# More chunks fetched by matrix products, two tiles to a slot, ahead of the late sum

## The chip, the cores and the metric

One core of one Trainium2 chip runs the whole kernel. The metric is the device time of one execution in microseconds (us); the time of the kernel before is the median of three runs. Engines: PE is TensorE (PEld its weight loads), DVE is VectorE, ACT is ScalarE, POOL is GpSimd, SP is SyncE, which here only issues DMAs.

## The reference

One layer of a graph network on N = 6250 nodes of 64 features with E = 200000 edges, float32, sorted by destination. Cut to what matters:

```
xs    = x[src]                                     # one row of x per edge
deg_w = max(seg(edge_weights), 1); deg_c = max(seg(1), 1)
gcn   = seg(edge_weights / sqrt(deg_w[src]*deg_w[dst]) * xs) @ Wgcn + bgcn
sage  = x @ Wsage_s + seg(xs) / deg_c @ Wsage_n + bsage
agg_w = seg(edge_weights * xs)
gin   = ((1 + gin_eps) * x + agg_w) @ Wgin + bgin
gconv = x @ Wgc1 + agg_w @ Wgc2 + bgc
eop   = seg(edge_weights * relu(xs + edge_attr)) @ Wedge + bedge
out   = layernorm(x + sum_k weights[k] * ops[k])
```

`seg` sums over the edges that end in a node. So every edge needs the row of its source node (a gather), a sum with its attribute row, a relu, and four sums per destination.

## The kernel before

The edges lie in 196 chunks of 1024 (`CHUNKS`), a chunk being 8 tiles of 128 edges. Sorted destinations make a chunk touch a window of at most 40 nodes, so its sums are one group of 8 matmuls of 128x128 by 128x120 (`segment_sums`, L1262): features against a one-hot of the destination, plain, weighted, and weighted with the source's root. VectorE makes the hots (`window_hots` L1071, `weigh` L1077), ScalarE the relu (L652), and VectorE adds the product into `sums` four chunks later (`add`, L1066).

The rows of the sources come in three ways:

- **Early chunks** (`EARLY` = 14): GpSimd gathers rows of x by indirect DMA, 8 to a chunk (`gather_early`, L528), while the degrees are still computed. `PACED` holds the gathers of later early chunks behind VectorE's degree loop (`weight_done`, L552). `HEAD` = 3 chunks are fetched ahead of a wait on the flipped indices. The root of the source's degree is made by matmuls (L1315) and four more VectorE operations.
- **Picked chunks** (`PICKED` = 22): no gather. A key of each source is broadcast over the partitions (`key_all`, L470); ScalarE turns it into a one-hot over nodes (`hot_nodes`: 7 squares L686 and a relu L689 for two tiles), TensorE multiplies the hot with the node table, split into a high and a low part, 7 x 2 matmuls to a tile (`pick_tile`, L1283, 128x128 by 128x462), and VectorE keeps one of 7 columns (`pick`: product L991, sum L995). Half a chunk is a unit; `unit_features`, `unit_product` and `add_unit` do for a unit what a late chunk has done to it (L1071, L1009 to L1012, L1077, L677, L1262 out of `early`, L1066).
- **Late chunks** (the other 160, `LATE`): GpSimd gathers rows of the node table, stored in DRAM once the degrees are known, by 8 indirect DMAs of 128 rows to a chunk (L562), into a ring of four chunks (`feat[:, u]`). The gather of a chunk waits for the sum of the chunk four before it (`chunk_product`, L559).

Order of the work. GpSimd's order is: early gathers, then a wait for the stored table (L554), then all late gathers. The other engines walk the late chunks: the early steps (late chunk u and early chunk u in one slot; in the last step two slots had no early chunk), then 11 turns of 12 slots, a slot being one late chunk. Two picked chunks lie in a turn, so one in 6 slots; the 8 tiles of a chunk go into the slots r = 0 to 5 as 1, 1, 2, 1, 1, 2 (`tiles_of`). In a slot TensorE does the late sum first, then the slot's tiles (`turn` at L1295), and VectorE does the late chunk first, then takes the tiles of the slot before it (`turn` at L1024). ScalarE makes four pairs of hots in 6 slots. Then `PLAIN` = 3 steps of 4 late chunks without fetched tiles follow. SP's queue loads the attributes of two late chunks at a time (L423), the keys of two chunks at a time (L470), the attributes of a picked chunk (L477), and, once all tiles are fetched, the two rows of degrees spread over 64 partitions each (L485), ahead of the last attribute loads.

The end: once all sums are added, ScalarE straightens and VectorE scales the sums (L717, L1145), TensorE multiplies them with the mixed weights (L1344, L1345), and seven groups are normalised and stored.

Of the kernel before, what the change touches and what calls it, by code (L numbers as in the profile page):

```python
# [33 lines left out]
P = 128  # L34
N, D = 6250, 64
# [10 lines left out]
EARLY = 14  # L46
PICKED = 22
HEAD = 3
PACED = 3
# [24 lines left out]
SLOTS = 6  # L74
# [5 lines left out]
PLAIN = 3  # L80
ROUND = 1.5 * 2.0 ** 23
assert CHUNKS == STEPS * UNROLL and 0 < EARLY % UNROLL < UNROLL and ACCS == UNROLL == LAG and NT >= WINDOW and NT % GROUP == 0 and 2 * PAD > WINDOW
# [5 lines left out]
def build(nc, x, src, dst, edge_attr, edge_weight, mix, Wgcn, bgcn, Wsage_s, Wsage_n, bsage,  # L88
          gin_eps, Wgin, bgin, Wgc1, Wgc2, bgc, Wedge, bedge, out):
    ctx = ExitStack()  # L90
    with ctx:
# [102 lines left out]
        e_key = sb("e_key", [P, PICKED, TILES])  # L194
        e_digit = scratch[:, 0:PICKED * TILES]
# [41 lines left out]
        rows_sb = sb("rows_sb", [NT, 2, P])  # L237
# [79 lines left out]
        key_ready, key_stored, key_loaded = sem("key_ready"), sem("key_stored"), sem("key_loaded")  # L317
# [3 lines left out]
        attr_g_loaded = sem("attr_g_loaded")  # L321
# [16 lines left out]

        def tiles_of(r):

            return (((0, 0),), ((0, 1),), ((0, 2), (0, 3)), ((1, 0),), ((1, 1),), ((1, 2), (1, 3)))[r]

        HOT_BLOCKS = {0: (0, 0), 2: (0, 1), 3: (1, 0), 5: (1, 1)}
# [54 lines left out]
        def _(sp):  # L398
# [19 lines left out]
            with sp.Fori(0, n_pass) as v:  # L418
# [45 lines left out]
                with sp.Fori(0, ROUNDS) as s:  # L464
# [22 lines left out]
                load_attributes(LATE_STEPS - 1, 0)  # L487
                load_last()
# [79 lines left out]
        def _(act):  # L568
# [78 lines left out]
            with act.Fori(0, n_pass) as v:  # L647
# [31 lines left out]
                def hot_nodes(s, n, keys, half, pair):  # L679
# [3 lines left out]
                    act.wait_ge(key_loaded, (v * ROUNDS + s + 1) * 16)  # L683
                    act.wait_ge(picked, made * 2 + 2)
                    for a in range(SPLIT):
                        last = nc.scalar.activation(to[:, :, a], keys[:, tile:tile + 2], ACT.Square, bias=minus_ids[:, a:a + 1])  # L686
# [4 lines left out]
                def turn(s, begun=True):  # L691
                    for m in range(TURN_CHUNKS * SLOTS):
                        c, r = s * TURN_CHUNKS + m // SLOTS, m % SLOTS
                        if r in HOT_BLOCKS:
                            half, pair = HOT_BLOCKS[r]
                            hot_nodes(s, 2 * c + half, keys_of[m // SLOTS], half, pair)
# [3 lines left out]
                        if r == 3:  # L700
                            relu_unit(2 * c, 0)
# [4 lines left out]
                early_step(EARLY_STEPS - 1, EARLY % UNROLL, following=False)  # L706
# [30 lines left out]
        def _(dve):  # L737
# [177 lines left out]
            key_flat = e_key[:, :, :].rearrange("p c j -> p (c j)")  # L915
# [453 lines left out]
```

## Time and profile before

| what | value |
|---|---|
| median of 3 runs | 1819.29 us (1818.75 to 1819.44) |
| the profiled execution | 1820.44 us, its span 1818.6 us |
| mean granted TensorE clock | 0.854 of full speed |
| busy, share of the span | PE 66%, PEld 60%, DVE 53%, ACT 40%, POOL 74% |
| indirect gathers of late chunks | 1280, mean 958 ns, 0.3 us between two |
| software DMA queue, hardware DMA queue | 15.9% and 12.5% of 16 engines' span |

The span runs from the first to the last instruction. A timeline row has the start, the busy time, the engine, the line of the kernel with its operation, how often, and in brackets how long the engine sat idle before it and what ended that. Issuing a DMA, branches and register work are not counted as busy.

### The profile page before, as it was taken

How to read it: one execution, taken by the hardware profiler on the slowest of the kernel's cores; microseconds unless marked ns; L12 is line 12 of the kernel's file. 1: busy time of each engine (PE TensorE's matmuls, PEld its weight loads, DVE VectorE, ACT ScalarE, POOL GpSimd, SP SyncE). 2: the span in 40 equal slices, each digit the busy share in tenths (PEclk: the TensorE clock that was granted, in tenths of full speed). 3: DMA queues.
4: the chain of work that ended last, by engine and by line, in shares of the span. 5: the costliest groups of instructions: out<-in, count | busy, mean ns of one | idle time of the engine just before them, and what ended most of it. 6: DMA issues, size and time to landing. Idle time of an engine off the chain costs nothing.

```text
span 1818.6 us, 23032 instructions
## 1 busy us (share of the span) xinstructions
PE 1194.6 (66%) x6229; PEld 1084.4 (60%) x6229; DVE 956.8 (53%) x2582; ACT 719.2 (40%) x1181; POOL 1340.1 (74%) x1410
## 2 busy tenths in 40 slices
PE   2007687676768676767777777767677767775246
PEld 1006687666657666766666666667666756675246
DVE  6995777544545444444444444454545454545226
ACT  4994334333343434343434242424343434341004
POOL 7777777777777777777777777777777777777770
PEclk9999967788988898889888889898988898888657
DMA  6112444322222223222222222222222222222521
GB/s 115 24 25 63 154 125 119 98 51 69 69 57 65 56 68 69 57 66 66 57 69 63 57 69 57 74 58 57 69 63 57 69 60 71 57 57 62 110 52 38
DMA packets 81254, 124.63 MB, mean 69 GB/s; under 512 B 28855, under 2 KB 30630, under 8 KB 80008
## 3 DMA queue, kind: packets, MB, share of 16 engines
q0 software_dynamic: 44544, 48.32, 15.9%
q1 hardware_dynamic: 34966, 74.37, 12.5%
q10 hardware_dynamic: 1650, 1.04, 0.3%
q14 instruction: 79, 0.65, 0.1%
q8 instruction: 15, 0.25, 0.1%
HBM read 120.23 MB, written 3.40 MB: 68 GB/s over the span
## 4 chain that ended last, share of the span: by engine, by line
POOL 67%; issue 23%; DVE 4%; PE 3%; DMA 2%; POOLq 1%; SPq 0%; DVEq 0%
POOL ring L562 64%; POOL early_x L528 3%; DVE early L873 2%; DMA ring<-node_table,e_src 2%; PE psum L1262 1%; PE psum L1344 1%; PE psum L1345 1%; DMA sums<-in_dst 0%; PE psum L1283 0%; POOLq L559 0%; DVE ring L1077 0%; DVE sums L1066 0%; DVE e_dst L786 0%; POOLq L560 0%; DVE least L762 0%
## 5 line engine op out<-in xcount | busy, mean ns | idle before, releaser
L562 POOL DMA_INDIRECT ring<-node_table,e_src x1280 | 1226.8, 958 | 392.4 <-issue 390.9
L1262 PE MATMUL psum<-ring 128*128 128x120 f32 x2560 | 450.9, 349 | 438.8 <-DVE ring L1077 438.8
L1262 PEld LDWEIGHTS psum<-ring 128*128 128x128 f32 x2560 | 416.8, 255 | 483.7 <-DVE ring L1077 388.7
L1283 PE MATMUL psum<-table_hi,node_hot 128*128 128x462 f32 x1232 | 500.3, 406 | 0.0
L1283 PE MATMUL psum<-table_lo,node_hot 128*128 128x462 f32 x1232 | 479.5, 389 | 0.0
L652 ACT ACTIVATE ring<-attr 128x512 f32<-128x512 f32 x160 | 101.1, 632 | 796.6 <-DVE attr L956 796.6
L953 DVE TENSOR_TENSOR psum<-e_w,ring 128x8 f32<-128x8 f32 x160 | 30.3, 189 | 704.8 <-DMA ring<-node_table,e_src 704.8
L1283 PEld LDWEIGHTS psum<-table_hi,node_hot 128*128 128x128 f32 x1232 | 254.5, 207 | 27.8
L1283 PEld LDWEIGHTS psum<-table_lo,node_hot 128*128 128x128 f32 x1232 | 251.2, 204 | 27.6
L686 ACT ACTIVATE node_hot<-early,minus_ids 128x256 fp32r<-128x256 f16 x616 | 254.7, 497 | 1.4 <-DMA early<-key_rows 1.4
L689 ACT ACTIVATE node_hot<-node_hot,ones 128x1792 fp32r<-128x1792 f32 x88 | 157.7, 1792 | 2.9
L1077 DVE TENSOR_TENSOR ring<-ring,psum 128x320 f32<-128x320 f32 x320 | 141.7, 484 | 5.0
L1066 DVE TENSOR_TENSOR sums<-sums,psum 64x40 f32 (+1 forms) x654 | 128.6, 197 | 26.0 <-PE psum L1262 10.1
L528 POOL DMA_INDIRECT early_x<-in_x,early_idx x112 | 108.5, 969 | 42.7 <-issue 37.5
L1262 PE MATMUL psum<-early 128*128 128x120 f32 x576 | 92.4, 320 | 29.3 <-ACT early L672 29.3
L995 DVE TENSOR_REDUCE early<-early 128x65 f32<-128x455 f32 x176 | 108.3, 626 | 4.6
L956 DVE TENSOR_TENSOR attr<-attr,ring 128x512 f32<-128x512 f32 x160 | 110.1, 688 | 0.0
L1262 PEld LDWEIGHTS psum<-early 128*128 128x128 f32 x576 | 89.0, 231 | 33.9 <-ACT early L672 32.0
L991 DVE TENSOR_TENSOR early<-psum,digit_hot 128x455 f32<-128x455 f32 x176 | 108.2, 625 | 0.0
L1071 DVE TENSOR_TENSOR ring<-e_win,psum 128x320 f32<-128x320 f32 (+1 forms) x160 | 77.3, 483 | 42.4 <-issue 40.1
L873 DVE SCALAR_TENSOR_TENSOR early<-attr,scratch,psum 128x1024 bf16<-128x1024 f32 x80 | 96.2, 1283 | 0.0
L604 ACT ACTIVATE ring<-attr,scratch 128x1024 bf16<-128x1024 f32 x82 | 92.9, 1158 | 1.0 <-ACT e_src L593 1.0
(160 smaller groups left out, 622.3 us busy)
## 6 DMA issues: line engine op xcount, KB each, us to landing
attr<-in_edge_attr SPq DMA_DIRECT2D x79, 512.0 KB
ring<-node_table,e_src POOLq DMA_INDIRECT x1280
early<-in_edge_attr SPq DMA_DIRECT2D x36, 256.0 KB, 2.8
src_all<-in_src SPq DMA_DIRECT2D x7, 1024.0 KB, 5.6
early<-key_rows SPq DMA_DIRECT2D x11, 512.0 KB, 3.6
early_x<-degree_rows SPq DMA_DIRECT2D x2, 1568.0 KB, 18.0
early_x<-in_x,early_idx POOLq DMA_INDIRECT x112
node_table<-sums SPq DMA_DIRECT2D x1, 1666.0 KB, 5.9
```

The lines of the kernel that those rows point to most:

```text
L528: nc.gpsimd.indirect_dma_start(out=early_x[:, c, j], out_offset=None, in_=x, in_offset=bass.IndirectOffsetOnAxis(ap=early_idx[:, c, j:j + ...
L562: nc.gpsimd.indirect_dma_start(out=feat[:, u, j, D:BLOCK], out_offset=None, in_=table, in_offset=bass.IndirectOffsetOnAxis(ap=e_src[:, c + ...
L686: last = nc.scalar.activation(to[:, :, a], keys[:, tile:tile + 2], ACT.Square, bias=minus_ids[:, a:a + 1])
L689: nc.scalar.activation(to, to.bitcast(F32), ACT.Relu, bias=ones[:, 0:1], scale=-2.0).then_inc(node_hot_made, 1)
L873: last = nc.vector.scalar_tensor_tensor(out=kept[0:rows, k % TURNS], in0=row_dst[0:rows, g], scalar=slots[0:rows, n:n + 1], in1=w_ps[g][0: ...
L956: nc.vector.tensor_tensor(out=attr[:, u], in0=attr[:, u], in1=feat[:, u, :, D:2 * D], op=ALU.add).then_inc(summed_in, 1)
L991: nc.vector.tensor_tensor(out=picks[:, k % 2], in0=pick_ps[k % 2].rearrange("p (b c) -> p c b", b=SPLIT)[:, 0:D + 1], in1=hot_c, op=ALU.mu ...
L995: last = nc.vector.tensor_reduce(out=feat_g[:, half, k, D:2 * D + 1], in_=picks[:, k % 2], axis=AX.X, op=ALU.add)
L1066: last = nc.vector.tensor_tensor(out=sums[of, k, to], in0=sums[of, k, to], in1=acc[ps, part * WINDOW:(part + 1) * WINDOW], op=ALU.add)
L1077: return nc.vector.tensor_tensor(out=to[:, :, k], in0=to[:, :, 0], in1=by.unsqueeze(2).to_broadcast([P, n, WINDOW]), op=ALU.mult)
L1262: last = nc.tensor.matmul(to[:, 0:3 * WINDOW], features[:, j, 0:2 * D], hots[:, j].rearrange("p k n -> p (k n)"), start=(j == 0), stop=(j ...
L1283: last = nc.tensor.matmul(pick_ps[k % 2], node_hot[:, k, a], part[:, a * SPLIT:(a + 1) * SPLIT].rearrange("p b c -> p (b c)"), start=a == ...
```

## The change

`EARLY` goes from 14 to 16, `PICKED` from 22 to 32, so the late chunks from 160 to 148. A turn has 8 slots instead of 12 (`SLOTS` 6 to 4), there are 16 turns, every slot fetches two tiles, and one plain step follows instead of three. `PACED` goes to 5. TensorE does a slot's tiles ahead of its late sum; VectorE takes the tiles of the slot before ahead of its late chunk. Keys are loaded chunk by chunk, attributes unit by unit, each with a semaphore per half; the degree rows are spread behind all other loads. `e_key` and `rows_sb` lose buffers of their own, and VectorE's memset of the second half of `sums` waits for the degree rows' store as well.

```
-EARLY = 14
-PICKED = 22
+EARLY = 16
+PICKED = 32
 HEAD = 3
-PACED = 3
+PACED = 5
...
-SLOTS = 6
+SLOTS = 4
...
-PLAIN = 3
+PLAIN = 1
...
-        rows_sb = sb("rows_sb", [NT, 2, P])
+        rows_sb = sums[0:NT, 1, NT * TROW:NT * TROW + 2 * P].rearrange("t (k p) -> t k p", k=2)
...
+                def load_keys(c, k, begun):
+
+                    if begun:
+                        sp.wait_ge(node_hot_made, (v * PICKED + c - 1) * 4 + 1)
+                    sp.dma_start(key_all[:, k * CHUNK:(k + 1) * CHUNK], key_rows[bass.ds(c * CHUNK, CHUNK)].rearrange(
+                        "(a e) -> a e", a=1).to_broadcast([P, CHUNK])).then_inc(key_loaded[k], 16)
+
+                def load_unit(c, half):
+
+                    sp.wait_ge(relu_g, (v * PICKED + c) * 2 + half + 1)
+                    sp.dma_start(attr_g[:, half].rearrange("p j d -> p (j d)"), edge_attr[bass.ds((c + EARLY) * CHUNK, CHUNK), :].rearrange(
+                        "(p j) d -> p (j d)", p=P)[:, half * HALF * D:(half + 1) * HALF * D]).then_inc(attr_g_loaded[half], 16)
+
+                def turn(s, begun=True):
                     for m in range(TURN_CHUNKS * SLOTS):
-                        c = s * TURN_CHUNKS + m // SLOTS
-                        if m == 3:
-                            sp.wait_ge(early_product, (v + 1) * EARLY + 1)
-                            sp.wait_ge(node_hot_made, (v * PICKED + c) * 4 + 1)
-                            sp.dma_start(key_all, key_rows[bass.ds(c * CHUNK, TURN_CHUNKS * CHUNK)].rearrange(
-                                "(a e) -> a e", a=1).to_broadcast([P, TURN_CHUNKS * CHUNK])).then_inc(key_loaded, 16)
+                        k, r = m // SLOTS, m % SLOTS
+                        c = s * TURN_CHUNKS + k
                         if m % 2:
                             load_attributes(EARLY_STEPS + s * TURN_STEPS + m // UNROLL, m % UNROLL // 2)
-                        if m % SLOTS == 4:
-                            sp.wait_ge(early_product, (v + 1) * EARLY + 1)
-                            sp.wait_ge(relu_g, (v * PICKED + c) * 2 + 2)
-                            sp.dma_start(attr_g.rearrange("p s j d -> p (s j d)"), edge_attr[bass.ds((c + EARLY) * CHUNK, CHUNK), :].rearrange(
-                                "(p j) d -> p (j d)", p=P)).then_inc(attr_g_loaded, 16)
-                for i in range(LATE_STEPS - PLAIN, LATE_STEPS - 1):
-                    for half in range(2):
-                        load_attributes(i, half)
+                        if r == 1:
+                            if begun or k:
+                                load_unit(c - 1, 1)
+                            else:
+                                sp.wait_ge(early_product, (v + 1) * EARLY + 1)
+                            load_keys(c, k, begun)
+                        if r == 3:
+                            load_unit(c, 0)
+
+                turn(0, begun=False)
+                with sp.Fori(1, ROUNDS) as s:
+                    turn(s)
+                load_attributes(LATE_STEPS - 1, 0)
+                load_unit(PICKED - 1, 1)
+                load_last()
...
-                        if r in HOT_BLOCKS:
-                            half, pair = HOT_BLOCKS[r]
-                            hot_nodes(s, 2 * c + half, keys_of[m // SLOTS], half, pair)
+                        hot_nodes(s, 2 * c + r // 2, m // SLOTS, r // 2, r % 2)
                         late_chunk(EARLY_STEPS + s * TURN_STEPS + m // UNROLL, m % UNROLL)
                         if r == 0 and (begun or m):
                             relu_unit(2 * c - 1, 1)
-                        if r == 3:
+                        if r == 2:
                             relu_unit(2 * c, 0)
 
                 far_sources(0, 0, 0)
                 with act.Fori(0, EARLY_STEPS - 1) as i:
                     early_step(i)
-                early_step(EARLY_STEPS - 1, EARLY % UNROLL, following=False)
+                early_step(EARLY_STEPS - 1, following=False)
...
+            dve.wait_ge(rows_stored, 16)
...
+                        if r:
+                            half, pair = (r - 1) // 2, (r - 1) % 2
+                            pick(2 * c + half, c, half, (2 * pair, 2 * pair + 1))
+                        elif begun or m:
+                            pick(2 * c - 1, c - 1, 1, (2, 3))
                         features(i, u)
                         if r in (1, 3) and (begun or m > SLOTS):
                             dve.wait_ge(added_g, v * UNITS + 2 * c + (r == 3))
-                        elif m == 0 and not begun:
-                            dve.wait_ge(early_added, v * EARLY + EARLY + 1)
+                        elif m < 2 and not begun:
+                            dve.wait_ge(early_added, v * EARLY + EARLY + m)
                         add(i * UNROLL + u - LAG, u - LAG, firsts[u])
                         weigh_hots(i, u)
-                        if r:
-                            for half, k in tiles_of(r - 1):
-                                pick(2 * c + half, c, half, (k,))
-                            if r == 3:
-                                unit_features(2 * c, c, 0)
-                        elif begun or m:
-                            pick(2 * c - 1, c - 1, 1, (2, 3))
+                        if m == 0 and not begun:
+                            add_early(EARLY - 1, EARLY - LAG + 1)
+                        if r == 2:
+                            unit_features(2 * c, c, 0)
+                        elif r == 0 and (begun or m):
...
+                        if slot == 0:
+                            pick(UNITS - 1, PICKED - 1, 1, (2, 3))
                         features(i, u, last=i == LATE_STEPS - 1)
                         if slot in (1, 3):
                             dve.wait_ge(added_g, v * UNITS + UNITS + (slot == 3))
                         add(i * UNROLL + u - LAG, u - LAG, firsts[u])
                         weigh_hots(i, u)
                         if slot == 0:
-                            pick(UNITS - 1, PICKED - 1, 1, (2, 3))
...
+                        for pair in range(2):
+                            pick_tile(2 * c + r // 2, 2 * (r % 2) + pair)
                         late_chunk(i, u)
-                        for half, k in tiles_of(r):
-                            pick_tile(2 * c + half, k)
-                        if r == 4:
+                        if r == 3:
```

## Rows read from the trace of the kernel before

**Rows 1.** The page, its chain of work that ended last, by engine.

```profile
POOL 67%; issue 23%; DVE 4%; PE 3%; DMA 2%; POOLq 1%; SPq 0%; DVEq 0%
```

**Rows 2.** Longest waits between engines, 345 to 1700 us (total, times, longest).

```profile
DVE psum L953 <- DMA ring<-node_table,e_src: 643.0, 135, 7.4
...
PE psum L1262 <- DVE ring L1077: 380.0, 131, 8.0
POOL ring L562 <- issue: 328.1, 1076, 0.3
...
DVE ring L1071 <- issue: 40.1, 20, 4.4
```

**Rows 3.** Groups of instructions, 500 to 1600 us (busy, mean ns, idle before).

```profile
L562 POOL DMA_INDIRECT ring<-node_table,e_src x877 | 833.2, 950 | 267.4 <-issue 266.8 <-PE psum L1262 0.6
...
L689 ACT ACTIVATE node_hot<-node_hot,ones 128x1792 fp32r<-128x1792 f32 x73 | 130.8, 1791 | 2.4
...
L995 DVE TENSOR_REDUCE early<-early 128x65 f32<-128x455 f32 x146 | 89.9, 626 | 3.8
L991 DVE TENSOR_TENSOR early<-psum,digit_hot 128x455 f32<-128x455 f32 x146 | 89.8, 625 | 0.0
```

**Rows 4.** Busy time, count, granted clock (PEclk), DMA by stretch.

```profile
200.00:250.00 50.00, 38.20 (x241) 37.33 (x241) 36.51 (x103) 19.34 (x20) 38.42 (x39) 0.79 0.46 140
500.00:600.00 100.00, 71.02 (x355) 64.22 (x355) 47.13 (x136) 39.82 (x69) 75.64 (x80) 0.83 0.28 65
1060.00:1062.00 2.00, 2.00 (x9) 1.81 (x9) 0.00 (x0) 1.24 (x1) 1.69 (x2) 0.63 0.30 64
1062.00:1064.00 2.00, 2.00 (x11) 1.80 (x10) 0.49 (x1) 0.00 (x0) 1.39 (x2) 1.00 0.15 28
```

**Rows 5.** GpSimd's timeline, 75 to 165 us.

```profile
79.05 0.95 POOL L528 DMA_INDIRECT early_x<-in_x,early_idx  x1 [0.31 <-issue]
80.30 0.95 POOL L528 DMA_INDIRECT early_x<-in_x,early_idx  x1 [0.30 <-issue]
83.65 0.96 POOL L528 DMA_INDIRECT early_x<-in_x,early_idx  x1 [2.40 <-DVE early L873]
...
154.52 0.95 POOL L528 DMA_INDIRECT early_x<-in_x,early_idx  x1 [0.30 <-issue]
155.77 0.95 POOL L528 DMA_INDIRECT early_x<-in_x,early_idx  x1 [0.30 <-issue]
159.12 3.85 POOL L562 DMA_INDIRECT ring<-node_table,e_src  x1 [2.39 <-issue]
```

**Rows 6.** VectorE's timeline, 175 to 192 us.

```profile
180.31 5.32 DVE L933 MEMSET sums<- 128x6312 f32 x1 [18.17 <-issue]
...
189.88 0.17 DVE L953 TENSOR_TENSOR psum<-e_w,ring 128x8 f32<-128x8 f32 x1
```

**Rows 7.** GpSimd's timeline, 1128 to 1132 us.

```profile
1128.74 0.95 POOL L562 DMA_INDIRECT ring<-node_table,e_src  x1 [0.30 <-issue]
1129.99 1.11 POOL L562 DMA_INDIRECT ring<-node_table,e_src  x1 [0.30 <-issue]
```

**Rows 8.** TensorE's timeline, 811 to 821 us.

```profile
811.42 0.59 PE L1283 MATMUL psum<-table_lo,node_hot 128*128 128x462 f32 x1
811.80 0.59 PE L1283 MATMUL psum<-table_hi,node_hot 128*128 128x462 f32 x1
...
820.24 0.37 PE L1283 MATMUL psum<-table_hi,node_hot 128*128 128x462 f32 x1
820.45 0.38 PE L1283 MATMUL psum<-table_lo,node_hot 128*128 128x462 f32 x1
```

**Rows 9.** TensorE's timeline in two slots, 1050 to 1070 us.

```profile
1053.93 1.04 PE L1262 MATMUL psum<-early 128*128 128x120 f32 x8
1057.38 3.16 PE L1262 MATMUL psum<-ring 128*128 128x120 f32 x16 [2.40 <-DVE ring L1077]
...
1067.25 2.04 PE L1262 MATMUL psum<-ring 128*128 128x120 f32 x16 [0.32 <-DVE ring L1077]
```

**Rows 10.** VectorE's timeline, 1064 to 1072 us.

```profile
1064.94 0.18 DVE L953 TENSOR_TENSOR psum<-e_w,ring 128x8 f32<-128x8 f32 x1 [1.51 <-DMA ring<-node_table,e_src]
...
1066.31 0.89 DVE L1077 TENSOR_TENSOR ring<-ring,psum 128x320 f32<-128x320 f32 x2
1067.11 1.16 DVE L991 TENSOR_TENSOR early<-psum,digit_hot 128x455 f32<-128x455 f32 x2
1068.19 1.15 DVE L995 TENSOR_REDUCE early<-early 128x65 f32<-128x455 f32 x2
...
1069.65 0.43 DVE L1012 TENSOR_TENSOR early<-early 128x256 f32<-128x256 f32 x1
...
1071.01 0.62 DVE L1066 TENSOR_TENSOR sums<-sums,psum 128x40 f32 x3 [0.35 <-issue]
```

**Rows 11.** VectorE's timeline, 318 to 336 us.

```profile
321.00 0.68 DVE L956 TENSOR_TENSOR attr<-attr,ring 128x512 f32<-128x512 f32 x1
```

**Rows 12.** SyncE's queue, 145 to 1705 us.

```profile
150.60 0.29 SPq L414 DMA_DIRECT2D degree_rows<-rows_sb  x1
...
334.78 0.36 SPq L470 DMA_DIRECT2D early<-key_rows  x1
...
1699.39 1.16 SPq L485 DMA_DIRECT2D early_x<-degree_rows  x2
```

**Rows 13.** ScalarE's timeline, 330 to 345 us.

```profile
338.46 2.90 ACT L686 ACTIVATE node_hot<-early,minus_ids 128x256 fp32r<-128x256 f16 x7 [1.42 <-DMA early<-key_rows]
```

**Rows 14.** All engines, 1697 to 1785 us.

```profile
1722.25 0.18 DVE L953 TENSOR_TENSOR psum<-e_w,ring 128x8 f32<-128x8 f32 x1 [22.23 <-DMA ring<-node_table,e_src]
...
1724.66 8.37 PE L1262 MATMUL psum<-ring 128*128 128x120 f32 x48 [21.28 <-DVE ring L1077]
...
1774.96 0.94 POOL L562 DMA_INDIRECT ring<-node_table,e_src  x1 [0.30 <-issue]
1777.39 0.18 DVE L953 TENSOR_TENSOR psum<-e_w,ring 128x8 f32<-128x8 f32 x1 [7.34 <-DMA ring<-node_table,e_src]
```

More of the change, by code:

```diff
@@ L79 @@
 ROUNDS = PICKED // TURN_CHUNKS
-PLAIN = 3
+PLAIN = 1
 ROUND = 1.5 * 2.0 ** 23
-assert CHUNKS == STEPS * UNROLL and 0 < EARLY % UNROLL < UNROLL and ACCS == UNROLL == LAG and NT >= WINDOW and NT % GROUP == 0 and 2 * PAD > WINDOW
+assert CHUNKS == STEPS * UNROLL and EARLY % UNROLL == 0 and SLOTS == HALF and ACCS == UNROLL == LAG and NT >= WINDOW and NT % GROUP == 0 and 2 * PAD > WINDOW
 assert EARLY % 2 == 0 and TURN_CHUNKS == 2 and BASE <= P and NPAD // SPLIT < 2048
@@ L193, in build @@
         minus_ids = sb("minus_ids", [P, SPLIT])
-        e_key = sb("e_key", [P, PICKED, TILES])
-        e_digit = scratch[:, 0:PICKED * TILES]
+        e_digit, key_flat = (scratch[:, k * PICKED * TILES:(k + 1) * PICKED * TILES] for k in range(2))
         key_bias = sb("key_bias", [P, 3])
@@ L236, in build @@
         row_means = sb("row_means", [P, 3])
-        rows_sb = sb("rows_sb", [NT, 2, P])
+        rows_sb = sums[0:NT, 1, NT * TROW:NT * TROW + 2 * P].rearrange("t (k p) -> t k p", k=2)
+        assert NT * TROW + 2 * P <= SUMS
         h_node = parts_h[:, :].rearrange("p (t d) -> p t d", d=D)
@@ L316, in build @@
         added = sem("added")
-        key_ready, key_stored, key_loaded = sem("key_ready"), sem("key_stored"), sem("key_loaded")
+        key_ready, key_stored = sem("key_ready"), sem("key_stored")
+        key_loaded = [sem(f"key_loaded{k}") for k in range(TURN_CHUNKS)]
         key_bias_set, key_row_step = sem("key_bias_set"), sem("key_row_step")
@@ L320, in build @@
         pick_taken, pick_summed = sem("pick_taken"), sem("pick_summed")
-        attr_g_loaded = sem("attr_g_loaded")
+        attr_g_loaded = [sem(f"attr_g_loaded{half}") for half in range(2)]
         summed_g, relu_g, hots_g_ready = sem("summed_g"), sem("relu_g"), sem("hots_g_ready")
@@ L677, in relu_unit, with hot_nodes @@
                     nc.scalar.activation(feat_g[:, half, :, 0:D], attr_g[:, half], ACT.Relu).then_inc(relu_g, 1)
-                def hot_nodes(s, n, keys, half, pair):
+                def hot_nodes(s, n, k, half, pair):
                     made = v * (2 * UNITS) + n * 2 + pair
                     to, tile = node_hot[:, 2 * pair:2 * pair + 2], half * HALF + 2 * pair
-                    act.wait_ge(key_loaded, (v * ROUNDS + s + 1) * 16)
+                    act.wait_ge(key_loaded[k], (v * ROUNDS + s + 1) * 16)
                     act.wait_ge(picked, made * 2 + 2)
                     for a in range(SPLIT):
-                        last = nc.scalar.activation(to[:, :, a], keys[:, tile:tile + 2], ACT.Square, bias=minus_ids[:, a:a + 1])
+                        last = nc.scalar.activation(to[:, :, a], keys_of[k][:, tile:tile + 2], ACT.Square, bias=minus_ids[:, a:a + 1])
                     last.then_inc(node_far, 1)
@@ L1010, in unit_features @@
                     nc.vector.tensor_tensor(out=wroot_g, in0=weights, in1=feat_g[:, half, :, 2 * D], op=ALU.mult)
-                    dve.wait_ge(attr_g_loaded, (v * PICKED + c + 1) * 16)
+                    dve.wait_ge(attr_g_loaded[half], (v * PICKED + c + 1) * 16)
                     nc.vector.tensor_tensor(out=attr_g[:, half], in0=attr_g[:, half], in1=feat_g[:, half, :, D:2 * D],
@@ L1115, in _ @@
                     early_step(i)
-                early_step(EARLY_STEPS - 1, chunks=EARLY % UNROLL)
+                early_step(EARLY_STEPS - 1)
                 turn(0, begun=False)
@@ L1326, in _ @@
                     early_step(i)
-                early_step(EARLY_STEPS - 1, EARLY % UNROLL)
+                early_step(EARLY_STEPS - 1)
                 turn(0, begun=False)
```

7 lines of the change are left out of this document (removed).

## The prediction

> **What bounds the kernel now.** I read the chain of work that ended last first: 67% of it is GpSimd and 23% "issue", nearly all of it the 0.3 us between two of GpSimd's gathers [rows 1]. Then the waits. Over the 1355 us of the late stream VectorE waited 643 us for gathers, TensorE 380 us for VectorE's hots, GpSimd 328 us for nothing but its own issue, 1076 times 0.3 us [rows 2]. In 1100 us of it GpSimd issued 877 gathers, (833.2 + 267.4) / 877 = 1.255 us each, and waited for TensorE 0.6 us in all [rows 3]. So a late chunk costs 8 x 1.255 = 10.04 us on GpSimd, everything else keeps pace with it, and each of the other engines is idle for a part of every slot: of 100 us TensorE is busy 71.0, VectorE 47.1, ScalarE 39.8 [rows 4]. GpSimd's queue is also full ahead of the table: early gathers every 1.25 us up to 155.77 us, the first late one at 159.12 [rows 5]. The time is therefore GpSimd's number of gathers times its rate, plus the head and the tail.
>
> **The change, part by part.** The sum is made against the profiled execution, 1820.44 us with a span of 1818.6; the median of the runs is 1.15 us below it.
>
> *Late gathers.* 12 chunks fewer, 96 gathers x 1.255 us [rows 3] = -120.5 us on the bound.
>
> *Early gathers.* 2 chunks more, 16 gathers ahead of the late ones on the same queue. Spaced as in 79.05 to 80.30 they cost 16 x 1.25 = 20.0 us; after each 28 there is one gap of 2.4 us instead of 0.3 (83.65 and 159.12 are two of the four) [rows 5]; a fifth would bring another 2.1. I take 21.0 and keep 20.0 and 22.1 as ends. The late gathers then start at about 180 us instead of 159. `PACED` = 5 keeps the waits on VectorE's degree loop where they were for the last chunk (turn 19 of 20, from 2 x (15 - 5) - 1), long past when GpSimd comes there; it costs nothing. The other engines were ready for the first late chunk only at 189.88 us, when it had lain there for some 15 us [rows 6]; now it lands at 180 + 10 + 2.4 (last issue to VectorE's start, 1774.96 to 1777.39 [rows 14]) = 192.5, so they no longer run behind GpSimd. This is worth nothing on the bound but gives the ring back its slack. The memset at 180.31 now waits for the degree rows' store too; that DMA is issued at 150.60 [rows 12], and the memset had another reason to come 18.17 us after the work before it [rows 6]: nothing.
>
> *GpSimd's rate with a busier VectorE.* With VectorE busy 36.5 of 50 us a chunk took 50 / 39 x 8 = 10.26 us, against 100 / 80 x 8 = 10.0 in the late stream with 47.1 of 100 [rows 4]. Single gathers grow, as 1.11 us instead of 0.95 beside the small operations of a unit [rows 7]. Twenty more units x 0.16 = +3.2 us, two more slots of the early kind x 0.22 = +0.4. The upper end is the early rate over all 128 fetching slots, 128 x 0.22 = 28 us; the lower end is 0, since gathers beside the picks themselves show 0.95. I take 3.6, because the added operations are those of rows 7 and not the early ones. The Trainium skill (SBUF — State Buffer, Who interferes with whom) says that a VectorE operation in a two-port mode, or with two SBUF inputs against a GpSimd operation that reads SBUF, takes the port pair for its whole length; by it the unit's sum of 0.43 us would be the longest addition, 20 x 0.43 = 8.6 us instead of 3.2, an estimate by that page. The growth of 0.16 us in the trace is below a full lock.
>
> *Does a slot still fit under 10.04 us?* Here lies the case. All 128 slots of the turns now fetch two tiles. TensorE, at the full clock: 28 matmuls, one each 0.21 us [rows 8], 5.9 us; late sum 2.04; a unit's product 1.04 in every second slot, 0.5 [rows 9]. Together 8.5. The nearest whole slot, the one of two tiles that starts at 1057.38, took 1067.25 - 1057.38 - 0.32 = 9.55 us, its sum and first matmuls at the half clock (PEclk 0.63 in 1060 to 1062, 1.00 behind) [rows 4, 9]; it too is below 10.04, though with half a unit's product it comes to 10.07. VectorE: two tiles 2.3 us, late chunk about 2.9, unit about 1.5 every second slot and its addition 0.6: 6.3 us [rows 10]. ScalarE: 7 squares 2.90 [rows 13], relu 1.79 [rows 3], 4.7 us for a pair of hots, 0.63 for the late relu and half of 0.42: 5.5 us.
>
> Sums are not enough, so the order. Let T be the landing of a slot's gather. VectorE: sum and addition by T + 1.4, hots by T + 2.3 (1066.31 is 1.37 behind 1064.94 and lasts 0.89) [rows 10], in even slots the unit until T + 4.3 and its addition until T + 5; then the tiles, which frees the accumulators. ScalarE in an even slot does the unit's relu at T + 4.3 to 4.7 and then the next hots until T + 9.4. TensorE's tiles of the odd slot so start at T + 9.4 and end at T + 15.3, which is 5.3 into that slot; its late sum ends at 7.3, the unit's product at 8.4. The next hots are ready by then (1.4 + 4.7 = 6.1), so the even slot's tiles run from 8.4 to 14.3, 4.3 into it, the sum ends at 6.3 and the following tiles wait for their hots at 9.4. The pattern closes with a period of 10.04. TensorE is idle about 1.5 us a slot, with no idle stretch as long as the 2.40 ahead of 1057.38 [rows 9] after which the clock fell, so I expect it mostly at the full level. That fetches go ahead of the sum delays `chunk_product` from about T + 5 to T + 8.4; GpSimd asks for it only at T - 2.4 + 3 x 10.04 = T + 27.7. Hence nothing: the cover is 19 us, and the stall of VectorE at a loop's turn (4.4 us at the longest) [rows 2] goes under it too. VectorE's tiles ahead of the late chunk fall into its wait for the gather, and cost nothing.
>
> *Handover.* The first keys wait for the last early product. Before, the first hots began 338.46 - 321.00 = 17.5 us behind the sum of the last early slot [rows 11, 13], keys issued at 334.78 [rows 12], and two slots without an early chunk lay between. Now none does, and TensorE puts the first tiles ahead of the late sum: 17.5 + 4.7 + 5.9 + 2.0 = 30.1 us behind T of the last early slot, 20 behind its own T, under the 27.7. Each further slot gains some 1.5 us. Nothing, cover 7.6 us.
>
> *Tail.* The degree rows held up the gathers in flight: issued at 1699.39, the next chunk came only at 1722.25, then three chunks were worked off in about 8.4 us of TensorE [rows 12, 14]. Now they go out when the last tile is fetched, some 5 us behind T of the last fetching slot, four late chunks from the end: gathers resume at T + 28, three chunks with the last unit are done by T + 39 or 40, and the last gather lands at T + 40.4. I add 1 us; the ends are 0 and 6. The last attributes now go out ahead of them, which takes away a collision. From the last gather on nothing changes.
>
> Sum: -120.5 + 21.0 + 3.6 + 1 = -94.9 us. The profiled execution goes to 1725.5 us (span 1723.7), the timed median to 1819.3 - 94.9 = 1724.4 us.
>
> **Rivals.** *A, the chain of a slot becomes the bound, but a mild one.* For it: TensorE's 9.55 us slot leaves 0.5, and sum, hots, tiles and columns hang on each other over three engines. Against: the pattern above has over 1 us in hand and starts with the ring full. At 10.4 us a slot: 1724.4 + 128 x 0.36 = 1770 us.
>
> *B, slower than before: TensorE stays at 1.2 GHz in the fetching slots.* At that level a matmul of a tile comes every 0.38 us (811.42 to 811.80) [rows 8] and a late sum takes about 3.7. A slot is 28 x 0.38 + 3.7 + 1 = 15.3 us, 128 x 5.3 = 678 us, the time 2400 us. It decides once the mean slot is 94.9 / 128 = 0.74 us longer than GpSimd's, 10.8 us. For it: the clock falls after short idle stretches today (mean 0.83 in 500 to 600 us) [rows 4]. Against: a slot at the half level fills TensorE completely, and after some us of uninterrupted work the rows show full level again. The Trainium skill (TensorE: Matmul & The Clock Gate, HAM oscillation) describes matmul bursts that start throttled after each wait for data; in this kernel the fall at 1058 is such a case, and the rule would speak for B only if the idle time stayed, while the change fills it.
>
> *C, the gathers' rate falls to that of the early steps*, a port or queue effect of the busier engines: 1724.4 + 24 = 1749 us at the most.
>
> *D, a collision at a seam*: the handover blocks the ring, or the spread of degree rows reaches the last gather. 5 to 17 us, 1729 to 1741 us.
>
> That the change does not do what it says, with the late chunks not falling by 12, the counts exclude.
>
> **How the numbers follow.** Forecast 0.80; C in part or full 0.05; D 0.05; A 0.07; B 0.03. The range must hold the forecast's own ends, -120.5 + 20.0 = -100.5 (1718.8 us) below, and C and D above, to 1745. A and B are left out. A measurement of this kernel can tell about 0.2% from no change, 3.6 us. Faster: all but B and a tail of A, 0.96; within 0.2% 0.01; slower 0.03.
>
> **What would show it.** Right: 1184 late gathers and 128 early ones; still 1.25 to 1.26 us per gather with idle time put down to issue; the first late one near 180 us; the last to end near 43 us before the end of the span; TensorE near 85% busy in the turns with a granted clock above 0.9, VectorE near 63%, still waiting for gathers. Wrong: GpSimd waiting for TensorE's late sum in the turns (A, B), single gathers above 1.0 us throughout (C), or VectorE's last wait for a gather above 9 us (D).

## The result and the profile after

The change makes the kernel faster: the median goes from 1819.37 to 1717.1 us (8 runs each, 1715.97 to 1718.54 after), ratio 0.9437, 95% interval 0.9426 to 0.9447. That is 102.3 us less where 94.9 were forecast, and 1.7 us below 1718.8 us, the low end that the forecast gives. The direction and the largest term came as forecast; the term for GpSimd's rate came with the other sign. The profiled execution after took 1712.93 us with a span of 1711.1, so it lies 4.2 us below its own median; the spans of the two profiled executions differ by 107.5 us. The accounts below are made between these two, and a second pair is set beside them.

The page of the kernel after, its chain by engine, answers to [rows 1]:

```profile
POOL 68%; issue 23%; DVE 6%; PE 2%; POOLq 1%; DMA 0%; SPq 0%; DVEq 0%
```

GpSimd is the bound as before. Its waits and those of the others, 365 to 1600 us (total, times, longest), against [rows 2]:

```profile
POOL ring L572 <- issue: 301.7, 990, 0.3
DVE psum L961 <- DMA ring<-node_table,e_src: 270.9, 117, 3.5
...
PE psum L1295 <- ACT node_hot L699: 140.8, 60, 9.4
```

GpSimd has no row in which it waits for TensorE. VectorE's wait for gathers, 577 us before in the same stretch (643 between 345 and 1700 us), has fallen to 271, and still it waits in 117 slots: the late chunks are still late to it, not it to them. TensorE waits for hots 60 times, once in two slots, in the places where the prediction put it. The busy time by stretch (PE, PEld, DVE, ACT, POOL, granted clock, DMA, GB/s), against [rows 4]:

```profile
500.00:600.00 100.00, 88.14 (x484) 80.06 (x484) 58.47 (x167) 54.44 (x95) 75.61 (x81) 0.93 0.28 67
```

TensorE's busy share in that stretch went from 71 to 88%, its granted clock from 0.83 to 0.93, GpSimd's busy share stayed (75.64 and 75.61). TensorE's first tile of a slot, then its late sums in two slots (the slot's gather came to VectorE at 1010.10 and 1020.31 us), and the next first tile that waited:

```profile
1008.56 0.67 PE L1295 MATMUL psum<-table_hi,node_hot 128*128 128x462 f32 x1 [3.72 <-ACT node_hot L699]
...
1016.10 1.94 PE L1274 MATMUL psum<-ring 128*128 128x120 f32 x16
1017.87 1.06 PE L1274 MATMUL psum<-early 128*128 128x120 f32 x8
1024.66 1.94 PE L1274 MATMUL psum<-ring 128*128 128x120 f32 x16
1028.48 0.48 PE L1295 MATMUL psum<-table_hi,node_hot 128*128 128x462 f32 x1 [1.88 <-ACT node_hot L699]
```

The sums begin 6.0 and 4.35 us behind the landing (forecast 5.3 and 4.3), and the tiles wait for hots once in the pair of slots, until T + 8.2 (forecast 9.4). Here T is, as in the forecast, the landing of a slot's gather. These waits of TensorE last 1.8 to 3.7 us, and the tiles behind them run at 1.2 GHz (granted clock 0.50 from 1010 to 1012 and from 1030 to 1032 us) before the full level returns (0.98 from 1012 to 1014).

GpSimd's timeline at the seam from early to late gathers, against 159.12 in [rows 5]:

```profile
181.14 0.94 POOL L538 DMA_INDIRECT early_x<-in_x,early_idx  x1 [0.30 <-issue]
182.39 0.94 POOL L572 DMA_INDIRECT ring<-node_table,e_src  x1 [0.30 <-issue]
...
1667.40 0.94 POOL L572 DMA_INDIRECT ring<-node_table,e_src  x1 [0.30 <-issue]
```

From these starts the 107.5 us are taken apart:

| part | before | after | difference | forecast |
|---|---|---|---|---|
| start of the first late gather | 159.12 | 182.39 | +23.3 | +21.0 |
| 12 late chunks | 10.04 each | | -120.5 | -120.5 |
| rate, first 22 chunks | 231.4 | 227.1 | -4.4 | } |
| rate, the 126 others | 10.041 a chunk | 9.993 | -6.0 | } +3.6 |
| last late gather's start to the end | 43.6 | 43.7 | +0.1 | +1 |

(Chunk times are differences of the starts of every eighth gather.) The same account over a repeated profile of either kernel, spans 1815.9 and 1712.0: start +23.7, rate -3.1 and -4.5 us. The forecast's misses are the rate, with the wrong sign, and by 2 to 3 us the start.

### The profile page after: what moved, and what is told of

Its sections match the earlier page's. It is cut to its first block, busy times and chain, and to the rows that moved or that the text cites. A ratio compares the mean times of both kernels' runs of the same rounds, so it can differ in the third digit from the quotient of the medians.

```text
span 1711.1 us, 26824 instructions
## 1 busy us (share of the span) xinstructions
PE 1340.4 (78%) x7381; PEld 1226.7 (72%) x7381; DVE 1056.4 (62%) x2851; ACT 908.7 (53%) x1515; POOL 1256.2 (73%) x1330
## 4 chain that ended last, share of the span: by engine, by line
POOL 68%; issue 23%; DVE 6%; PE 2%; POOLq 1%; DMA 0%; SPq 0%; DVEq 0%
POOL ring L572 65%; DVE early L881 4%; POOL early_x L538 2%; PE psum L1356 1%; PE psum L1357 1%; DMA sums<-in_dst 0%; POOLq L569 0%; PE psum L1274 0%; SPq L370 0%; DVE e_dst L794 0%; DMA ring<-node_table,e_src 0%; POOLq L570 0%; DVE least L770 0%; DVE most L771 0%; DVE ring L1172 0%
## 5 line engine op out<-in xcount | busy, mean ns | idle before, releaser
L572 POOL DMA_INDIRECT ring<-node_table,e_src x1184 | 1125.5, 951 | 360.8 <-issue 360.8
L1295 PE MATMUL psum<-table_hi,node_hot 128*128 128x462 f32 x1792 | 726.1, 405 | 144.6 <-ACT node_hot L699 144.6
L1295 PE MATMUL psum<-table_lo,node_hot 128*128 128x462 f32 x1792 | 712.1, 397 | 0.0
L1295 PEld LDWEIGHTS psum<-table_hi,node_hot 128*128 128x128 f32 x1792 | 368.6, 206 | 199.4 <-issue 155.8
L1295 PEld LDWEIGHTS psum<-table_lo,node_hot 128*128 128x128 f32 x1792 | 368.3, 206 | 43.7
L696 ACT ACTIVATE node_hot<-early,minus_ids 128x256 fp32r<-128x256 f16 x896 | 370.0, 494 | 8.3 <-DMA early<-key_rows 8.3
L1274 PE MATMUL psum<-ring 128*128 128x120 f32 x2368 | 303.8, 284 | 36.3 <-DVE ring L1088 36.3
L1274 PEld LDWEIGHTS psum<-ring 128*128 128x128 f32 x2368 | 300.6, 200 | 43.2 <-DVE ring L1088 37.3
L999 DVE TENSOR_TENSOR early<-psum,digit_hot 128x455 f32<-128x455 f32 x256 | 157.5, 631 | 225.5 <-PE psum L1295 199.3
L699 ACT ACTIVATE node_hot<-node_hot,ones 128x1792 fp32r<-128x1792 f32 x128 | 229.1, 1790 | 4.2
L964 DVE TENSOR_TENSOR attr<-attr,ring 128x512 f32<-128x512 f32 x148 | 101.9, 689 | 0.0
```

The lines of the kernel that those rows point to most:

```text
L572: nc.gpsimd.indirect_dma_start(out=feat[:, u, j, D:BLOCK], out_offset=None, in_=table, in_offset=bass.IndirectOffsetOnAxis(ap=e_src[:, c + ...
L696: last = nc.scalar.activation(to[:, :, a], keys_of[k][:, tile:tile + 2], ACT.Square, bias=minus_ids[:, a:a + 1])
L699: nc.scalar.activation(to, to.bitcast(F32), ACT.Relu, bias=ones[:, 0:1], scale=-2.0).then_inc(node_hot_made, 1)
L964: nc.vector.tensor_tensor(out=attr[:, u], in0=attr[:, u], in1=feat[:, u, :, D:2 * D], op=ALU.add).then_inc(summed_in, 1)
L999: nc.vector.tensor_tensor(out=picks[:, k % 2], in0=pick_ps[k % 2].rearrange("p (b c) -> p c b", b=SPLIT)[:, 0:D + 1], in1=hot_c, op=ALU.mu ...
L1274: last = nc.tensor.matmul(to[:, 0:3 * WINDOW], features[:, j, 0:2 * D], hots[:, j].rearrange("p k n -> p (k n)"), start=(j == 0), stop=(j ...
```

## Experiments

The question is where the 7 us beyond the forecast come from, and whether the forecast's reasons for the other 95 hold: that GpSimd bounds before and after, that the orders cost and give nothing, and that a slot has about 1.5 us in hand.

### The changed kernel again

> The changed kernel once more. Theory R (GpSimd's rate): the gathers of the late stream come every 9.99 us a chunk again, against 10.04 in the kernel before, with almost none of them lengthened, since VectorE's sum of a unit now lies between two gather starts; the first late gather starts near 182 us, the time is 1717 us, 102 us below the kernel before. Rival N (the profiled execution was a lucky one): the rate of this profile is 10.04 us a chunk, and the 4 us between the profiled execution and the median lie in it.

Measured: ratio 0.9434 (0.9421 to 0.9447), 1713.2 us beside 1815.7 us for the kernel before in these runs. 9.989 us a chunk behind the first 22, not one chunk above 10.06 us there; first late gather at 182.72. The rate repeats, so it is no lucky execution. Absolute medians of one kernel wander by some 4 us between sets of runs (1819.4, 1815.7, 1814.8 and 1818.7 for the kernel before; the last three sets are from three chips), so from here on runs are compared by their ratios to the kernel before in their own set.

### VectorE's columns behind the late chunk

```
                         features(i, u)
                         ...
                         weigh_hots(i, u)
+                        pick(...)          # was ahead of features(i, u)
```

> VectorE takes the fetched tiles behind the late chunk again, everything else as changed. Theory R: GpSimd stays the bound; VectorE's sum of a unit moves about 2.3 us later against the gathers and again falls onto a gather start, so 64 units can lengthen a gather by 0.16 us each: 0 to 10 us more than the changed kernel, 1717 to 1727 us, with gathers above 1.05 us beside L1020. Tiles are fetched behind the point at which VectorE frees the accumulators (T + 2.9), 5.9 us, sum 2, unit 0.5: closes under 10. Rival S (the order on VectorE is needed for the slot to fit): the slot becomes longer than 10.04 us, each 0.1 us of it 12.8 us of time.

Measured: ratio 0.9460 (0.9447 to 0.9473), that is 0.0026 x 1816 = 4.7 us more than the changed kernel's 0.9434. GpSimd remains the bound, now at 10.048 us a chunk, with 46 of 125 chunks above 10.06. Behind the first 22 chunks 54 gathers are lengthened, together by 5.6 us, and each of them begins inside VectorE's sum of a unit (L1020); in the changed kernel's two profiles no gather is lengthened by that sum. (The rate costs some 7 us, and 2.6 come back between the last gather's start and the end, 41.1 us for 43.7.) One lengthened gather, on GpSimd's and VectorE's timeline:

```profile
827.12 0.94 POOL L572 DMA_INDIRECT ring<-node_table,e_src  x1 [0.30 <-issue]
828.18 0.42 DVE L1020 TENSOR_TENSOR early<-early 128x256 f32<-128x256 f32 x1
828.37 1.06 POOL L572 DMA_INDIRECT ring<-node_table,e_src  x1 [0.30 <-issue]
```

The gather starts inside VectorE's sum of a unit. In the changed kernel the same sum lies between two starts:

```profile
1002.65 0.94 POOL L572 DMA_INDIRECT ring<-node_table,e_src  x1 [0.30 <-issue]
1002.95 0.42 DVE L1020 TENSOR_TENSOR early<-early 128x256 f32<-128x256 f32 x1
1003.90 0.94 POOL L572 DMA_INDIRECT ring<-node_table,e_src  x1 [0.30 <-issue]
```

And in the kernel before, in front of the gather of 1.11 us at 1129.99 [rows 7]:

```profile
1129.86 0.42 DVE L1012 TENSOR_TENSOR early<-early 128x256 f32<-128x256 f32 x1
```

VectorE's slot is timed by the landing of a gather, and the gathers come at a fixed distance, so the sum meets the same point of a gather in slot after slot: in eight of ten slots with such a sum it begins 0.97 to 1.10 us behind a gather's start here, so the next start, 1.25 us behind that one, falls into it; in the repeated changed kernel it begins 0.12 to 0.32 us behind. Theory R holds; rival S (the order is needed for the slot to fit) falls.

### TensorE's late sum ahead of the tiles

```
+                        late_chunk(i, u)
                         for pair in range(2):
                             pick_tile(2 * c + r // 2, 2 * (r % 2) + pair)
-                        late_chunk(i, u)
```

> TensorE does the late sum ahead of the tiles again, VectorE keeps taking the tiles ahead of its late chunk. Theory: now a loop goes through both engines in each slot: VectorE's sum to hots 2.3 us, TensorE's late sum 2.0, half a unit's product 0.5, tiles 5.9, VectorE's columns of the last tile 1.3: 12.0 us, longer than GpSimd's 10.0. 128 slots x 2.0 = 250 us more, about 1967 us, GpSimd waiting for TensorE. Rival: the engines' slack hides it and the time stays 1717 us.

Measured: 2261.2 us, ratio 1.2457 (1.244 to 1.2474): 548 us more than the changed kernel where 250 were expected. The loop is there; its waits, 500 to 2000 us:

```profile
DVE early L999 <- PE psum L1295: 871.3, 208, 8.2
...
POOL ring L572 <- PE psum L1274: 462.8, 105, 5.3
```

and TensorE's two sums in a pair of slots:

```profile
1003.08 3.46 PE L1274 MATMUL psum<-ring 128*128 128x120 f32 x16 [3.55 <-DVE ring L1088]
1016.97 3.77 PE L1274 MATMUL psum<-ring 128*128 128x120 f32 x16 [4.53 <-DVE ring L1088]
```

Two slots last 29.1 us (VectorE's L964 from 1000.89 to 1030.03), 14.6 each, 4.6 over GpSimd's. The expectation added the loop at the full clock: 12.0 us. In the loop TensorE stands idle for 3.6 and 4.5 us ahead of each sum, and each sum then takes 3.5 to 3.8 us instead of 1.94; the mean granted clock is 0.81 between 500 and 600 us, and 0.50 in the two sums (1003 to 1005 and 1017 to 1019 us). That is rival B's mechanism at work in one of the two orders: idle time through a dependence, then matmuls at 1.2 GHz, which lengthen the dependence. Of the missing 2.6 us a slot the slower sums make 1.5 to 1.8; the rest was not separated.

### Both orders as before

> Both orders as in the kernel before, 32 fetched chunks and two tiles a slot as changed. Theory: no loop through both engines; TensorE starts the tiles at T + 4.8 and ends them at T + 10.7, ahead of the next hots at T + 12.3, so a slot fits: 1717 to 1730 us, GpSimd still the bound, gathers lengthened as in the kernel before. Then the count of chunks alone is the gain and the orders are not. Rival (the orders make two tiles a slot possible): a slot above 10.04 us, GpSimd waits for TensorE, tens of us more.

Measured: ratio 0.9457 (0.9444 to 0.947), 4.2 us more than the changed kernel. That is little, but no execution of the two overlaps in this set: the changed kernel's slowest took 1713.8 us, the fastest of this one 1715.1. Here 56 gathers are lengthened behind the first 22 chunks, all of them beginning inside L1020. So the chunks moved off the late stream carry 98 of the 102 us, and the two orders together 4. The orders are not needed for the slot to fit. Of the four combinations three fit: both new, both old, and TensorE's new beside VectorE's old (the first of these, ratio 0.9460). Only TensorE's old order beside VectorE's new one closes the loop.

### The orders alone, in the kernel before

> The kernel before (22 fetched chunks, turns of 12 slots) with the two orders of the change alone: TensorE's tiles ahead of the late sum, VectorE's columns ahead of the late chunk. Theory (count of gathers and the lock at their start): GpSimd stays the bound with its 160 late chunks; only the gathers that met VectorE's sum of a unit, about 22 x 0.16 us, are saved: 2 to 5 us less than the kernel before, the late stream at 10.01 instead of 10.04 us a chunk. Rival (the orders carry the gain): tens of us less.

Measured: ratio 0.9996 (0.9987 to 1.0005), no difference that can be told; the 2 to 5 us expected lie for the most part outside the interval. In the profile the gathers of the middle stretch, 800 to 1000 us, are none above 1.0 us, and the late stream behind its first 22 chunks runs at 10.006 us a chunk against 10.025 in a repeat of the kernel before, 2.6 us over 137 chunks. By the interval the orders alone gain at most 2.4 us of time. The rival of tens of us falls.

### A sum of 1024 columns more in each slot, both inputs in SBUF

```
+                        nc.vector.tensor_tensor(out=scratch[:, 0:1024]..., in0=<e_w>, in1=<e_dst>, op=ALU.add)
                         features(i, u)
```

> The changed kernel with one more operation on VectorE in each of the 128 fetching slots, ahead of the late chunk's features: a sum of 1024 columns, both inputs in SBUF, about 1.3 us, its result unused. Theory (lock at the start of a gather): a gather that starts while VectorE runs an operation with two SBUF inputs waits for its end. The operation is as long as the distance of two gather starts, so it meets one in each slot: 0.1 to 1.2 us a slot, 13 to 150 us, at the middle 80 us, in lengthened single gathers. Rival (VectorE's time itself is what costs): VectorE goes from 5.9 to 7.2 us busy a slot, still below 10, and the twin of this run with an input in PSUM shows the same time.

### The same with one input in PSUM

> The same added operation with one of its two inputs in PSUM, all else equal. Theory (lock): no gather is lengthened by it; the time is that of the changed kernel within 4 us. Rival (a busier VectorE costs): as long as its twin.

Measured: with both inputs in SBUF 1793.8 us, ratio 0.9883 (0.9866 to 0.9899), 0.0449 x 1815 = 81 us more than the changed kernel; with one input in PSUM 1712.8 us, ratio 0.9445 (0.9429 to 0.9461), 2 us off it, no difference that can be told. The groups of the two, 500 to 1600 us, first with SBUF alone:

```profile
L572 POOL DMA_INDIRECT ring<-node_table,e_src x825 | 849.0, 1029 | 251.4 <-issue 251.4
...
L1043 DVE TENSOR_TENSOR scratch<-e_w,e_dst 128x1024 f32<-128x1024 f32 x103 | 125.1, 1215 | 0.0
```

then with PSUM:

```profile
L572 POOL DMA_INDIRECT ring<-node_table,e_src x881 | 831.9, 944 | 268.5 <-issue 268.5
...
L1043 DVE TENSOR_TENSOR scratch<-psum,e_dst 128x1024 f32<-128x1024 f32 x110 | 133.5, 1214 | 0.0
```

VectorE's operation takes 1.21 us in both; a gather takes 1.029 us on the mean in the one and 0.944 in the other, and the distance between two is unchanged. One of them, SBUF alone:

```profile
1002.62 0.94 POOL L572 DMA_INDIRECT ring<-node_table,e_src  x1 [0.30 <-issue]
1003.21 1.21 DVE L1043 TENSOR_TENSOR scratch<-e_w,e_dst 128x1024 f32<-128x1024 f32 x1
1003.87 1.36 POOL L572 DMA_INDIRECT ring<-node_table,e_src  x1 [0.30 <-issue]
```

The gather begins 0.66 us into the sum and ends 0.42 us later than its neighbours would; the one that started 0.6 us ahead of the sum (1002.62, 0.94 us) lost nothing. So it is not VectorE's load that slows GpSimd but an operation with both inputs in SBUF that runs when a gather starts. By the Trainium skill (SBUF — State Buffer, Who interferes with whom) a VectorE instruction with two SBUF inputs contends with a GpSimd instruction that reads SBUF, and the contention is an exclusive lock. The pair of runs agrees, with the trace's addition that a gather already 0.6 us on its way is not touched.

The traces of all runs say it with one number. Behind the first 22 chunks, in the fourteen profiles together, 541 gathers are lengthened (by more than 0.03 us). Each began inside a VectorE sum of two SBUF inputs and is longer by what that sum still had to run, less 0.11 to 0.13 us. The 6699 that began inside any other VectorE operation are not lengthened; these have an input in PSUM or a single one in SBUF, or last 0.25 us at most.

### More work on TensorE

```
                     pe.wait_ge(pick_taken, q + 1)
+                    for again in range(4):      # 8 in the second
+                        nc.tensor.matmul(pick_ps[k % 2], node_hot[:, k, 0], <table_hi, first 7>, start=True, stop=True)
```

> The changed kernel with 4 more matmuls of 128x462 on TensorE for each fetched tile, 8 a slot, whose result is overwritten. Theory (GpSimd bounds, TensorE has about 1.5 us idle a slot): 8 x 0.21 = 1.7 us a slot, TensorE at 8.5 + 1.7 = 10.2 us: 0.2 us a slot over GpSimd, 25 us more, within 0 to 60 us. Rival (TensorE already sets the slot): the full 1.7 us a slot, 215 us more.

> 8 more matmuls for each fetched tile, 16 a slot, 3.4 us. Theory: TensorE at 8.5 + 3.4 = 11.9 us a slot becomes the bound, 1.9 us over GpSimd: 128 x 1.9 = 240 us more, with TensorE at the full clock throughout; together with the run of 4 more it gives the reserve of a slot. Rival (TensorE already sets the slot): 430 us more.

Measured: with 8 more a slot ratio 0.9463 (0.9447 to 0.9479), 5 us more; with 16 more 1901.6 us, ratio 1.0474 (1.0457 to 1.0492), 189 us more. Busy time, 1000 to 1200 us, with 8 and with 16:

```profile
1000.00:1200.00 200.00, 198.41 (x1122) 180.88 (x1121) 117.76 (x336) 109.05 (x191) 151.24 (x161) 1.00 0.28 68
```

```profile
1000.00:1200.00 200.00, 200.00 (x1113) 183.27 (x1112) 97.99 (x284) 96.58 (x169) 136.66 (x141) 1.00 0.25 60
```

With 8 more the expected cost of 25 us did not come: GpSimd has no wait for TensorE, though TensorE is busy for 198 of 200 us. The 5 us are lengthened gathers again: 19 behind the first 22 chunks, by 4.7 us together, all of them inside VectorE's sums of two SBUF inputs (L964 and L1020). VectorE waits for a gather in 82 slots instead of 117, so its sums lie elsewhere against the gathers' starts. With 16, TensorE is busy throughout, GpSimd waits for it, and the chunks come at 11.44 us on the mean; less 16 x 0.21 = 3.4 us that leaves 8.1 us for TensorE's own work in a slot, so the reserve of the changed kernel is 1.9 us at the full clock, where 1.5 were reckoned. The granted clock rises to 1.00 in both: rival B's rise in idle time runs the other way once TensorE has more to do.

### Four fetched chunks fewer

> The changed kernel with 28 fetched chunks instead of 32 and 152 late ones, six plain steps at the end. Theory: each late chunk costs GpSimd 10.0 us: 4 x 10.0 = 40 us more than the changed kernel, ratio to the kernel before 0.9437 + 0.022 = 0.966. Rival (part of the 102 us came from elsewhere, as the start or the tail): clearly less than 40 us.

Measured: ratio 0.9653 (0.9638 to 0.9668), 0.0219 x 1819 = 40 us more than the repeat of the changed kernel (within 4 us, by the two intervals), 10 us for each of the four late chunks. The term of 120.5 us stands.

### Four early chunks fewer

> The changed kernel with 12 early chunks instead of 16, 152 late ones, 32 fetched. Theory: 32 early gathers fewer, 40 us, but the late ones can't start before the stored table has landed, near 155.5 us, instead of 182.5: only 27 us are won and 40 us are paid for 4 late chunks, and the ring then runs full ahead of engines that are ready at 190 us: 13 to 20 us more than the changed kernel. Rival (an early chunk costs as much as a late one wherever it stands): the same time.

Measured: ratio 0.9557 (0.9542 to 0.9571), 22 us more than the repeat; 2 us above what was expected. GpSimd waits 21 us for the stored table:

```profile
155.57 0.95 POOL L577 DMA_INDIRECT ring<-node_table,e_src  x1 [20.98 <-DMA node_table<-sums]
```

So early chunks fill a time in which no late gather is possible; 27 of the 40 us come back as an earlier start, the rest does not, and the first 22 chunks take 233 us instead of 228 beside the table's split and the early steps.

### The kernel before, profiled again

> The kernel before, profiled once more. Theory (lock at the start of a gather): late stream at 10.04 us a chunk, median chunk 10.01, the gathers of the later steps that are lengthened each begin inside VectorE's sum of a unit (L1012). Rival: the rate wanders from one execution to the next and 9.99 is found here as well.

Measured: 10.025 us a chunk behind the first 22, median 10.01. Of the 159 gathers between 800 and 1000 us three are above 1.0 us, and all three begin inside L1012, 0.12 to 0.22 us behind its start; behind the first 22 chunks 22 are lengthened, all inside L1012. The rival falls for the mean; that the median chunk is 10.01 here and 9.99 in the changed kernel stays open (below).

## Why the prediction was right or wrong

- *GpSimd bounds before and after.* Right: the chain by engine, no wait for TensorE, and 10.0 us for a late chunk by the run with four fetched chunks fewer.
- *Late gathers, -120.5.* Right; the table shows 12 x 10.04.
- *Early gathers, +21.0 with ends 20.0 and 22.1.* Mis-sized: 23.3 to 23.7. No fifth gap came, so the 16 gathers cost 20.0. Some 1.1 us is the first gather's start (6.62 and 7.74 us), a term that the forecast left out. It waits for the load of the early chunks' indices, which the change makes larger: that load took 5.1 us with 12 early chunks, 5.6 to 6.1 with 14, and 6.5 us or more with 16. The rest, some 2.2 us, is a shift that I did not see: the gather of 3.85 us at 159.12 [rows 5] runs beside VectorE's split of the table, a late one then and an early one now. It left the late stream and entered the start, and cancels in the sum.
- *GpSimd's rate with a busier VectorE, +3.6.* This is the step that failed. It measured -10.4 us between the two profiled executions and -7.6 in the repeated pair. I priced units by the growth seen in rows 7, as if each unit brought its growth along. The growth depends on where VectorE's sum of a unit lies against a gather's start; the change moves the columns ahead of the late chunk, so the sum comes earlier, at T + 2.6 instead of about T + 4.8, and lengthens no gather. "The lower end is 0" was the mistake that cost the range: the growth in the kernel before could itself go away. The run with VectorE's old order brings back 4.7 us of time. The term is not one thing, though. Of the -6.0 us behind the first 22 chunks (-4.5 in the repeated pair) about 3.5 (2.3) are lengthened gathers that went away, and about 2.5 (2) are a shorter distance of all gathers, whose cause was not found (see the end). Of the -4.4 us in the first 22 chunks, 2.9 are the shift named above. The forecast also read the growth of 0.16 us as less than a full lock. The gather at 1129.99 began 0.13 us into the sum at 1129.86, so 0.29 us were left of it, and the gather grew by that less 0.13, as in every other case: it was the whole lock, met late.
- *A slot fits, nothing for the orders.* Right that it fits, with 1.9 us of reserve for 1.5 reckoned, and the times in the slot came within 1.2 us. "Nothing" for VectorE's order was wrong by those 4 us, which the forecast put neither there nor in the rate.
- *TensorE at full clock.* Granted clock 0.91 to 0.97 in the turns from 400 us on (above 0.9 expected), 88 to 92% busy (85 expected), VectorE 58 to 61% (63 expected). But "no idle stretch as long as the 2.40" was wrong, and by the forecast's own pattern, which has TensorE idle from 6.3 to 9.4 in every second slot: such stretches of up to 3.7 us came, with tiles at 1.2 GHz behind them. The reserve of the slot covered it.
- *Handover and tail.* GpSimd never waited; the tail kept its length, +0.1 for +1. The held-up gathers cost VectorE one wait of 16.1 us at 1652.62, and the last wait ahead of the last chunk was 3.98 us, below the 9 named as a sign of D.
- *Rivals.* A, B, C and D did not come. B's mechanism exists in this kernel, as the run with TensorE's old order shows at 548 us; my judgement that the change fills the idle time does not hold for TensorE's old order beside VectorE's new one.

The range missed for the same step: its low end took the rate at nothing. With the rate at -7.6 to -10.4 and the start at +23.3 to +23.7 the sum is -103.9 to -107.5, below the -100.5 of the low end; the start's error hid some of the rate's. Nor did the range allow for the medians of one kernel moving by 4 us between sets of runs.

## What to carry to other kernels

Where one queue is the bound, price a change by the number of items on that queue and its rate, and then ask of every stall now in its rate whether the change makes it go away, not only whether it adds to it. Where two engines exchange results in each slot, follow the loop through both for every combination of their orders: here VectorE's new order beside TensorE's old one closed a loop that cost 548 us, the other mixed one cost 5, and in the loop TensorE's work behind its idle stretches ran at 1.2 GHz. Vector sums with both inputs in SBUF belong between the starts of two GpSimd gathers, or get one input from PSUM.

## What the runs showed of the hardware

- A gather that starts while VectorE runs a sum of two SBUF inputs is longer by what the sum still has to run, less 0.11 to 0.13 us: 0.12 us with 0.23 left (at 828.37, the columns behind the late chunk), 0.42 with 0.55 left (at 1003.87), and so in all 541 cases. Where the sum began less than 0.045 us ahead of the gather, 52 of 85 gathers were not lengthened. The same sum with one input in PSUM adds nothing (944 ns a gather). One sum of 1.21 us in each of 128 slots costs 81 us of time, 0.63 us a slot.
- In the repeated profile of the changed kernel 28 of 168 gathers between 182 and 400 us are above 1.0 us. 21 began inside such a sum or inside a `tensor_scalar` from SBUF to SBUF; the other 7 were met by such a `tensor_scalar` 0.26 to 0.29 us behind their start and took 1.07 to 1.10 us.
- The quiet distance of two gathers is 1.251 us in the kernel before and 1.249 in the changed one, in every profile of either; with 1184 gathers that is about 2.5 us. The orders alone show the shorter one as well; the run with four chunks fewer ahead of the table and the one with VectorE's old order show the longer one (1.251 and 1.250). Both distances occur on one and the same chip, so it is not the chip. Its cause was not found.
